# Nineteen side blocks instead of thirteen, six of them made fp8 by ScalarE, and a later x1 in most steps

## The diff under test

The first column chunks of 19 blocks, not 13, are side visits: chunk 0 of rows 2 to 10 in step 1, chunks 0 and 1 of rows 11 and 12 in step 2, chunks 0 to 2 of rows 13 and 14 in step 3. In the steps of rows 11 to 14, six "both" visits less are left. The side visits of a row in steps 2 and 3 sum up in one pair of banks. The six of step 3 are turned into fp8 by ScalarE; ScalarE's and VectorE's counts of them are both made in the tail, from a second load. In steps from 4 on, the actions that make x1 stand one visit later; one early unit moves by a visit with them.

```diff
+SIDES_IN = {1: SIDE_ROWS[:9], 2: SIDE_ROWS[9:11], 3: SIDE_ROWS[11:]}
+SIDE_COLUMNS = {n: range(phase) for phase, rows in SIDES_IN.items() for n in rows}
+SIDE_PLACES = {2: ((0.12, 11, 0), (0.55, 11, 1), (0.65, 12, 0), (0.85, 12, 1)),
+               3: ((0.12, 13, 0), (0.3, 13, 1), (0.55, 13, 2), (0.65, 14, 0), (0.77, 14, 1), (0.9, 14, 2))}
...
-               (6, 3, 3, (4,)), (6, 11, 1, (5,)), (6, 14, 2, (5,)), (7, 3, 3, (5,)), (7, 7, 4, (4, 5)),
+               (6, 3, 3, (4,)), (6, 11, 1, (5,)), (6, 14, 2, (5,)), (7, 4, 3, (5,)), (7, 7, 4, (4, 5)),
...
-    return {"neigh": 1, "z": 2, "bias": 5, "swish": 5, "low": 8}
+    if phase < 4:
+        return {"neigh": 1, "z": 2, "bias": 5, "swish": 5, "low": 8}
+    return {"neigh": 2, "z": 3, "bias": 6, "swish": 6, "low": 9}
...
-    known = list(range(1 if row in SIDE_ROWS else 0, row))
+    known = list(range(len(SIDE_COLUMNS.get(row, ())), row))
...
-        sides = [(n, 0, "side") for n in SIDE_ROWS]
-        mixed = order[:SIDES_FROM]
-        for k in range(max(len(order) - SIDES_FROM, len(sides))):
-            mixed += sides[k:k + 1] + order[SIDES_FROM + k:SIDES_FROM + 1 + k]
+        sides = [(n, 0, "side") for n in SIDES_IN[1]]
+        step = (len(order) - SIDES_FROM) / len(sides)
+        placed = [(k, v) for k, v in enumerate(order)]
+        placed += [(SIDES_FROM - 0.5 + k * step, v) for k, v in enumerate(sides)]
+        mixed = [v for _, v in sorted(placed)]
...
+    placed += [(at, 3, n, [(n, c, "side")]) for at, n, c in SIDE_PLACES.get(row, ())]
...
+def made_by_scalar(v):
+    return v.kind == "side" and v.phase == 3
...
+            def make_f8(i):
+                sc.wait_ge(visit_used, USED[i] - F8_SLOTS)
+                folded = folded_by(USED.index(USED[i] - F8_SLOTS))
+                if folded:
+                    sc.wait_ge(pack_steps, folded)
+                sc.wait_ge(chunk_loaded[LOAD_SLOT[i]], LOADED[i])
+                nc.scalar.activation(f8ring[:, F8_SLOT[i], :], loaded(i), ACT.Copy, scale=ONE8,
+                                     saturate=False).then_inc(scalar_took, 1)
...
-                if COUNTED[i]:
+                if BY_SCALAR[i]:
+                    make_f8(i)
+                elif COUNTED[i]:
                     count(i)
-                if i - 2 in SIDES:
+                if i - 2 in SIDE_ENDS:
...
+            def check_side(i):
+                if CHECKS[i] > 1:
+                    ve.wait_ge(side_checked, CHECKS[i] - 1)
+                else:
+                    ve.wait_ge(pack_steps, len(PACK_STEPS))
+                ve.wait_ge(chunk_loaded[LOAD_SLOT[i]], LOADED[i])
+                k = COUNT_COLUMN[i]
+                nc.vector.scalar_tensor_tensor(out=folded[:, :].bitcast(f8), in0=loaded(i), scalar=1.0,
+                                               in1=code.broadcast_to([P, CHUNK]),
+                                               op0=ALU.is_equal, op1=ALU.mult, saturate=False,
+                                               accum_out=ones_direct[:, k:k + 1]).then_inc(side_checked, 1)
...
-                take(i)
+                if not BY_SCALAR[i]:
+                    take(i)
...
+                    pe.wait_ge(side_copied, SIDE_ROWS.index(max(SIDES_IN[min(v.row - 1, 3)])) + 1)
...
-                if n >= 2:
-                    pe.wait_ge(side_parked, n - 1)
-                pe.wait_ge(vector_took, VECTOR_TOOK[i])
...
+                apart = 2 if v.phase == 1 else 1
...
+                if n >= 2 and begins:
+                    pe.wait_ge(side_parked, n + 1 - apart)
+                if BY_SCALAR[i]:
+                    pe.wait_ge(scalar_took, SCALAR_TOOK[i])
+                else:
+                    pe.wait_ge(vector_took, VECTOR_TOOK[i])
...
-                        if n >= 2:
-                            pe.wait_ge(side_copied, n - 1)
+                        if n >= 2 and begins:
+                            pe.wait_ge(side_copied, n + 1 - apart)
+                        if v.phase > 1 and begins:
+                            pe.wait_ge(both_taken, v.phase - 1)
```

More of the change, by code:

```diff
@@ L66 @@
 LATE_ROWS = (2, 3)
-LATE_KINDS = ("side",)
 LATE_SLOTS = 4
@@ L123 @@
 MAIN = len(VISITS)
+def made_by_scalar(v):
+    return v.kind == "side" and v.phase == 3
 def counted_late(v):
-    return v.kind in LATE_KINDS or v.kind in ("pack", "lone") and v.row in (0,) + LATE_ROWS
+    return made_by_scalar(v) or v.kind == "side" and v.phase == 1 or v.kind in ("pack", "lone") and v.row in (0,) + LATE_ROWS
 LATE_OF = [i for i, v in enumerate(VISITS) if counted_late(v)]
+CHECKED = [i for i in LATE_OF if made_by_scalar(VISITS[i])]
+OTHERS = [i for i in LATE_OF if i not in CHECKED]
+LATE_OF = [i for _, i in sorted([((k + 0.5) / len(CHECKED), i) for k, i in enumerate(CHECKED)] +
+                                [((k + 0.5) / len(OTHERS), i) for k, i in enumerate(OTHERS)])]
 VISITS += [Visit(RB, at, VISITS[i].row, VISITS[i].c, "count") for at, i in enumerate(LATE_OF)]
@@ L154 @@
 COUNTED = [not counted_late(v) and (v.row > 0 and v.kind != "first" or v.kind in ("again", "count")) for v in VISITS]
-VECTOR_TOOK = running(v.kind != "count" for v in VISITS)
-SCALAR_TOOK = running(COUNTED)
-USED = VECTOR_TOOK
+BY_SCALAR = [v.kind != "count" and made_by_scalar(v) for v in VISITS]
+VECTOR_TOOK = running(v.kind != "count" and not a for v, a in zip(VISITS, BY_SCALAR))
+SCALAR_TOOK = running(a or counted for a, counted in zip(BY_SCALAR, COUNTED))
+USED = running(v.kind != "count" for v in VISITS)
 F8_SLOT = [(u - 1) % F8_SLOTS for u in USED]
@@ L169 @@
 SIDES = [i for i, v in enumerate(VISITS) if v.kind == "side"]
+SIDE_ENDS = [i for i in SIDES if VISITS[i].c == SIDE_COLUMNS[VISITS[i].row][-1]]
 def packed_groups(row):
@@ L186 @@
 DIRECT = len(COUNT_COLUMN)
+CHECKS = running(i >= MAIN and LATE_OF[i - MAIN] in CHECKED for i in range(len(VISITS)))
 COUNT_COLUMN.update({MAIN + k: COUNT_COLUMN[i] for k, i in enumerate(LATE_OF) if i in COUNT_COLUMN})
-TAKES = [i for i, v in enumerate(VISITS) if v.kind != "count"]
+TAKES = [i for i, v in enumerate(VISITS) if v.kind != "count" and not BY_SCALAR[i]]
 TAKE_AFTER = {i: j for i, j in zip(TAKES, TAKES[1:])}
@@ L199, with folded_by @@
 PACK_STEP = {step: k for k, step in enumerate(PACK_STEPS)}
+def folded_by(i):
+    v = VISITS[i]
+    if v.kind == "pack":
+        return PACK_STEP[INDEX[v.row, v.c | 1, "pack"], 4] + 1
+    return PACK_STEP[TAKE_AFTER[i], 3] + 1 if v.kind == "lone" else 0
 UNPACK_AT = {(phase, at - UNPACK_LEAD): n for n, (phase, at, _, _) in enumerate(EARLY_UNITS)}
@@ L293, in graph_block @@
         counts_made = sem("counts_made")
+        side_checked = sem("side_checked")
         pack_steps = sem("pack_steps")
@@ L376, in in_halves, with side_banks @@
             return buf.rearrange("p (a n) -> p a n", a=2)
+        def side_banks(n):
+            phase = len(SIDE_COLUMNS[SIDE_ROWS[n]])
+            if phase == 1:
+                return bank_first[0] if n % 2 else bank_again, bank_unit[n % 2]
+            return bank_again, bank_both[(phase + 1) % 2]
         block = ctx.enter_context(nc.Block())
@@ L392, in load_block @@
                 if before is not None:
-                    if VISITS[before].kind != "count":
+                    if VISITS[before].kind != "count" and not BY_SCALAR[before]:
                         sp.wait_ge(vector_took, VECTOR_TOOK[before])
-                    if COUNTED[before]:
+                    if BY_SCALAR[before] or COUNTED[before]:
                         sp.wait_ge(scalar_took, SCALAR_TOOK[before])
+                    if before >= MAIN and CHECKS[before]:
+                        sp.wait_ge(side_checked, CHECKS[before])
                 sp.dma_start(loaded(i), adj[v.row, v.c]).then_inc(chunk_loaded[LOAD_SLOT[i]], 16)
@@ L493, in side_copies @@
             def side_copies(i):
-                n, row = SIDES.index(i), VISITS[i].row
+                row = VISITS[i].row
+                n = SIDE_ROWS.index(row)
                 sc.wait_ge(side_first, n + 1)
-                nc.scalar.activation(parked(row), in_halves((bank_first[0] if n % 2 else bank_again)[:, :]),
+                nc.scalar.activation(parked(row), in_halves(side_banks(n)[0][:, :]),
                                      ACT.Copy, scale=UNSCALE).then_inc(side_parked, 1)
                 sc.wait_ge(visit_used, USED[i])
-                nc.scalar.activation(acc[:, row, :], bank_unit[n % 2][:, :], ACT.Copy, scale=UNSCALE)\
+                nc.scalar.activation(acc[:, row, :], side_banks(n)[1][:, :], ACT.Copy, scale=UNSCALE)\
                   .then_inc(side_copied, 1)
+            def make_f8(i):
[6 more added lines that the diff above has]
+                                     saturate=False).then_inc(scalar_took, 1)
             def count(i):
@@ L688, in take @@
                     ve.wait_ge(visit_used, USED[i] - F8_SLOTS)
+                    folded = folded_by(USED.index(USED[i] - F8_SLOTS))
+                    if folded:
+                        ve.wait_ge(pack_steps, folded)
```

(48 more changed lines are left out.)

## The program it belongs to

```python
def _L0_gnn_ref(x, adj, W, b):
    neigh1 = adj @ x
    x1 = jax.nn.swish(neigh1 @ W + b)
    neigh2 = adj @ x1
    return jax.nn.swish(neigh2 @ W + b)
h = jnp.maximum(_layernorm(x, axis=-1), 0.0)
x = x + _L0_gnn_ref(h, adj, L0_gnn_W, L0_gnn_b)
```

## Where the time went without the edit

| | |
|---|---|
| time, median of 3 (lowest, highest) | 967.84 us (967.46, 968.15) |
| the profiled execution: its own time, its span | 966.79 us, 965.0 us |
| busy: TensorE, VectorE, ScalarE | 922.4, 736.5, 621.4 us |
| matmuls | 4354 |
| mean granted TensorE clock, as a share of full speed | 0.996 |
| bytes read | 335.68 MB, 352 GB/s over the span |
| chain that ended last: TensorE, DMA, VectorE | 80%, 9%, 8% |

### Profiler output for the unedited kernel

The page is one execution under the profiler, slowest core; times in us unless marked ns, Lnnn a source line. Parts: engine busy times, 40 slices in busy tenths (PEclk is TensorE's granted clock), DMA queues, the critical chain, the costliest instruction groups (busy, mean ns, idle before and its releaser), DMA issues.

```text
span 965.0 us, 12426 instructions
## 1 busy us (share of the span) xinstructions
PE 922.4 (96%) x4354; PEld 431.5 (45%) x4354; DVE 736.5 (76%) x1254; ACT 621.4 (64%) x903; POOL 0.2 (0%) x4
## 2 busy tenths in 40 slices
PE   2879999998999999999999999999999999999997
PEld 0334443444444444444444444444444444544554
DVE  7988889999999988978879798877878534343455
ACT  6947641159898886949586878585848246795711
POOL 0000000000000000000000000000000000000000
PEclk9899999999999999999999999999999999999999
DMA  9999999999999998979898999898989495998601
GB/s 381 398 421 420 421 420 420 422 421 420 406 406 398 410 378 325 405 304 380 313 376 355 387 363 405 338 365 347 376 296 361 192 372 210 421 405 346 259 23 57
DMA packets 48449, 340.73 MB, mean 353 GB/s; under 512 B 5376, under 2 KB 5888, under 8 KB 7808
## 3 DMA queue, kind: packets, MB, share of 16 engines
q1 hardware_dynamic: 48384, 339.89, 88.4%
HBM read 335.68 MB, written 4.19 MB: 352 GB/s over the span
## 4 chain that ended last, share of the span: by engine, by line
PE 80%; DMA 9%; DVE 8%; issue 2%; ACT 0%; DVEq 0%; SPq 0%
PE bank_first L1007 33%; PE bank_unit L1044 21%; PE bank_both L1014 18%; DMA adj_ring<-adj_dram 7%; DVE f_ring L698 3%; PE bank_again L1014 2%; PE bank_z L982 2%; DMA x_parts<-adj_dram 2%; DVE f_ring L693 1%; PE bank_unit L1034 1%; DVE unpacked L653 1%; DVE folded L715 1%; PE bank_again L1034 1%; PE bank_first L1034 1%; PE bank_first L982 1%
## 5 line engine op out<-in xcount | busy, mean ns | idle before, releaser
L1007 PE MATMUL bank_first<-f_ring,h_parts 128*128 128x512 fp8e4 x1944 | 502.4, 382 | 35.0 <-DVE h_parts L681 21.4
L693 DVE SCALAR_TENSOR_TENSOR f_ring<-adj_ring,columns 128x2048 fp8e4<-128x2048 f32 x140 | 318.3, 2287 | 36.5 <-PE bank_both L1014 26.9
L1007 PEld LDWEIGHTS bank_first<-f_ring,h_parts 128*128 128x128 f16 x1944 | 189.9, 99 | 270.1 <-issue 24.8
L512 ACT ACTIVATE signs<-adj_ring 128x2048 uint8<-128x2048 uint32 x126 | 239.9, 1904 | 74.2 <-DMA adj_ring<-adj_dram 73.2
L1014 PE MATMUL bank_both<-f_ring,x_parts 128*128 128x512 fp8e4 x856 | 254.6, 379 | 0.0
L1044 PE MATMUL bank_unit<-unpacked,x_parts 128*128 128x512 fp8e4 x992 | 219.7, 379 | 0.0
L520 ACT ACTIVATE signs<-adj_ring 128x1024 uint8<-128x1024 uint32 x172 | 192.1, 1120 | 14.8 <-DMA adj_ring<-adj_dram 13.5
L698 DVE TENSOR_SCALAR f_ring<-adj_ring 128x2048 fp8e4<-128x2048 f32 x122 | 148.3, 1221 | 24.2 <-PE bank_both L1014 12.8
L1044 PEld LDWEIGHTS bank_unit<-unpacked,x_parts 128*128 128x128 f16 x992 | 97.0, 98 | 113.7
L748 DVE TENSOR_SCALAR unpacked<-packed 128x128 uint32<-128x128 uint32 (+1 forms) x340 | 61.9, 253 | 88.9 <-PE bank_unit L1044 88.9
L1014 PEld LDWEIGHTS bank_both<-f_ring,x_parts 128*128 128x128 f16 x856 | 83.7, 98 | 101.0
(11 more groups left out here) (76 smaller groups left out, 355.1 us busy)
## 6 DMA issues: line engine op xcount, KB each, us to landing
adj_ring<-adj_dram SPq DMA_DIRECT2D x262, 1024.0 KB, 8.3
h_parts<-adj_dram SPq DMA_DIRECT2D x44, 1024.0 KB, 7.5
x_parts<-adj_dram SPq DMA_DIRECT2D x6, 1024.0 KB, 23.6
acc<-x_dram SPq DMA_DIRECT2D x4, 1024.0 KB, 9.9
adj_ring<-x_dram SPq DMA_DIRECT2D x1, 4096.0 KB, 12.0
out_dram<-adj_ring SPq DMA_DIRECT2D x15, 256.0 KB, 2.0
out_dram<-adj_ring SPq DMA_DIRECT2D x2, 128.0 KB, 1.8
w_sb<-w_dram SPq DMA_DIRECT2D x1, 64.0 KB, 20.7
```

Of the source, the lines that this page charges most:

```text
L512: nc.scalar.activation(signs[:, SCALAR_TOOK[i] % 2, :], words, ACT.Sign, accum_out=filled_direct[:, k:k + 1]).then_inc(scalar_took, 1)
L693: nc.vector.scalar_tensor_tensor(out=to, in0=word, scalar=1.0, in1=code.broadcast_to([P, CHUNK]), op0=ALU.is_equal, op1=ALU.mult, saturate ...
L1007: last = nc.tensor.matmul(bank_first[v.row % 2][:, :], part[:, v.c * TPC + t, :], adj_tile, start=i == FIRST_OF[v.row] and t == 0 and part ...
```

## Timing with the edit

The edit cost 0.56% of the run time.

The changed kernel takes 973.84 us, the median of 6 (972.74 to 974.78), against 967.65 us before, again the median of 6: a ratio of 1.0056, 95% interval 1.0045 to 1.0067. It is slower, by about 6 us.

The account below looks back on a forecast made before the run. Loads were taken to bound the front (150 to 240 us), matmuls the end (650 to 700 us). 20.8 us off the end against 14.9 us added gains 5.8 us, less 0.8 us, so 5 us: 962.8 us, range 959 to 967.

Parts of the forecast that it names:

- The six checks go to VectorE in the tail, off the path: In the tail: VectorE's six checks take 13.7 us of its time, off the path.
- Six blocks moved from the matmul-bound end to the load-bound front gain 5.8 us: Steps 11 to 14 lose 20.8 us, steps 2 and 3 add 14.9 us of loading: 5.8 us gained, within 8.4 us idle.
- Three engines near 47 us in step 2, give back 0.8 us: In step 2: three engines near 47 us leave little slack, so 0.8 us of the gain is given back.
- ScalarE makes the block instead, about 1.9 us: In step 3: ScalarE makes each block, estimated from its 1.90 us count, sparing VectorE 2.29 us per block.
- ScalarE's in-order queue stalls TensorE about 2 us on each of the six, 974 us: Rival: copies of finished side-block sums wait for TensorE ahead of the next two fp8 blocks; 974 us; slower had chance 0.14.

## Afterwards

### Why the prediction was wrong

The main cause of the measured outcome is one wait of TensorE, 4.84 us long, in the tail, the part of the kernel behind step 15. ScalarE made six blocks of step 3 into fp8, and these were to be checked by VectorE in the tail, from a second load. The third of them was the first of six blocks that ScalarE counts for the tail's fifth row block; VectorE checks it only while it works on the sixth; and the load that reuses its slot, four places on, is one of the fifth's. SyncE issues loads in order, so that load and those behind it stood until the check was done, ScalarE and its swish stood for the loads, VectorE's residual for the swish, and TensorE for the unpacking behind the residual: 4.84 us of idle time, and 1.66 us from matmuls at a lower clock after it. Loading that one block three places later, with everything computed, ended the wait; from the first to the last product with W the tail again took 156.8 us, as before the change, and not 163.4 us; and the kernel took 0.9977 times the time before (965.96 against 967.61 us beside it), where the change as it stands took 1.0056 times.

- **"The six checks go to VectorE in the tail, off the path": this step failed.** They were priced as 13.7 us of busy time on an engine with room, and as such the price was right: six such operations on resident data, at the same places, left the kernel at 964.32 us, no slower than without any (966.31 us). What was left out, and so put at nothing, is what a check holds until it is done: a slot among four, in a queue that is served in order, on which ScalarE and, through it, VectorE's own later work depend. The Trainium skill, "DMA: Bandwidth & Descriptors", section "Anatomy of one DMA — SWDGE (gpsimd) path", says that a DMA engine does not wait on semaphores, and that the wait is the issuing sequencer's, before it sends the DMA off. The trace agrees: SyncE's wait ended at 857.12 us, the load was issued at 857.15 us, and no load was issued in the 13.4 us after SyncE's store at 843.38 + 0.34 us.

- **"Six blocks moved from the matmul-bound end to the load-bound front gain 5.8 us": right in kind, smaller in size.** No matmul is added or removed, so what can be gained is idle time of TensorE. From 150 to 240 us it went from 8.4 us to none, but from 120 to 150 us, where there had been none, it is now 4.1 us: the forecast looked for the room in the first stretch alone, while the side blocks of step 2 begin before it. The tail began 2.0 us sooner in the profiled execution of the changed kernel. With the same main part, in the kernel whose checks wait for nothing, it began 4.3 us sooner (797.6 against 801.9 us). So the term of 5.8 us measured 4.3 us at the best. The difference, 2.3 us, is a fall of the clock: both kernels wait 3.46 us for the second side block of step 2, and the 16 matmuls behind it took 6.2 us in one (147.37 to 153.56 us) and 3.5 us in the other. The first eight of the slow ones follow each other by about 0.42 us, the 1.2 GHz level, against 0.216 us at 2.4 GHz.

- **"Three engines near 47 us in step 2, give back 0.8 us" was too little.** The wait of 3.46 us is that point. The block was there by 143.16 us, when ScalarE, which had waited for it, began to count it; VectorE first finished a packing step, the low part of x1 and eight unpacking operations, and took the block at 145.02 us, for 2.28 us. So 1.86 us of the wait are VectorE's other work. This is read from the trace; taking that work elsewhere was not tried, and the cause of this wait stays argued, not shown. Another spacing of the side blocks did not shorten it: with the first one two blocks later it was 3.46 us again and the time 1.006 of before.

- **"ScalarE makes the block instead, about 1.9 us": the size was right (1905 ns), its use was not.** It freed VectorE (21.94 us of 30 from 210 to 240 us, against 26.04 us when VectorE makes the blocks), but TensorE is busy all of the 60 us from 180 to 240 us either way. With VectorE making them, and no checks in the tail, the kernel took 964.35 us against 967.61 us before, beside it (ratio 0.9957): 3 to 4 us of the 5 that were forecast. ScalarE's part brought the checks, and no time here shows a gain from it.

- **"ScalarE's in-order queue stalls TensorE about 2 us on each of the six, 974 us": the forecast's own way to the slower side named the right time for the wrong reason.** That 974 us is what was measured is luck: in step 3 TensorE waits for none of the six. ScalarE's order did cost time, but in the tail, where the swish stands behind a count whose load had not been issued.

- **The last 2.2 us, in no step of the forecast.** From the last product with W of the tail to the end of the span it is 8.5 us instead of 6.3. The engines' work there is the same, and their last instruction ends 4.5 us before the end of the span, not 2.3 us. In the last 7 us one of the two queues for instructions (q14) moves 3 packets, where it moved 1 before; with VectorE making the blocks it is 6.3 us and 1 packet again. In the other kernels where ScalarE makes the six it is 7.3 to 8.7 us and 3 packets, also where the checks are left out. What causes it stays open; the runs show only that it goes with the six blocks made by ScalarE.

The later place of the steps that make x1, from step 4 on, was not tried alone.

### What to carry to other kernels

Work that is moved off the path has two prices: the engine's time, and whatever it holds until it is done. Before calling a deferred step free, follow its buffer: which load reuses the slot, who issues that load and what is queued behind it, and which engine's program comes to the step and to that load's user in which order. If the user's turn comes before the step that frees the slot, the pipeline stands still however idle the engine is; an exchange of two entries in an order can mend it.

### What the runs showed of the hardware

The same wait can or cannot cost a fall of TensorE's clock. After 3.46 us of idle time at 148 us, eight matmuls took 3.60 us in the changed kernel and 1.90 us in the kernel with the checks' work alone, which has the same main part. Seven kernels, the changed one and the six of the experiments, have this wait, of 3.46 or 3.47 us. The sixteen matmuls behind it took 3.5 us in two of them, 5.0 to 5.2 us in three and 6.2 us in two; the tail then began at 797.6 and 798.2, at 799.1 to 799.8, and at 799.9 and 800.2 us. After the longer wait in the tail the clock was lower in both traces that have it: 32 matmuls took 8.73 us after 4.84 us of idle time and 9.43 us after 4.87 us, against 7.07 us. One profiled execution can therefore differ from the next by up to 2.7 us for such a wait. The Trainium skill, "TensorE: Matmul & The Clock Gate", section "Part 1: The HAM clock gate", says that the clock depends on how busy TensorE has lately been and that the moment of the change differs from run to run; the traces agree, 3.60 against 1.90 us behind waits of equal length.
